# Group 0's data first, weights split beside the first bodies, and a steady order that begins elsewhere

## The diff under test

Each weight gets a view over the memory of its own low half, and its load lands there; the arrays lie in memory by partition. One semaphore for each weight counts landing (16), high half and low half. Loads are queued in another order, group 0's x and ctx near the front. The splitting stands inside the bodies -1 and 0 of ScalarE, VectorE and GpSimd, and TensorE waits for each weight's semaphore where a body before the loop uses it. The integer weights are no longer converted in a step of their own: the rounding and the subtraction read the integers. `sel` arrives as bf16. The body begins with the query projection of its own group, where that stood near the end of the body before; a few steps change places (the bank lists with them). The diff, cut:

```diff
+def beginning(k, first):
+
+    return isinstance(k, int) and k == first
 
...
+        landed_in, W = {}, {}
+        for n in names + ["d_gate", "d_up", "d_down"]:
+            rows_, cols_ = (NHC, D) if n == "d_down" else (NC, HID) if n[0] == "d" else (NC, D)
+            with nc.sbuf_tensor(f"{n}_landed", [P, rows_ * cols_], I32 if n[0] == "d" else F32) as x:
+                landed_in[n] = x
+            lo = sb(f"{n}_lo", [P, rows_, cols_], F32R)
+            W[n] = (sb(f"{n}_hi", [P, rows_, cols_], F32R), lo)
...
@@ -319,11 +311,11 @@
 
         @block.sync
         def _(sp):
-            def weight(i):
-                if i >= SLOTS:
-                    sp.wait_ge(w_ready, i - SLOTS + 1)
-                src = io[names[i]].rearrange("(c p) n -> p c n", p=P)
-                sp.dma_start(stage[i % SLOTS].rearrange("p (c n) -> p c n", c=NC), src).then_inc(w_staged[i % SLOTS], 16)
...
-
             def body(k):
 
                 n = group(k + 1)
-                u = group(k)
                 i = group(k - 2)
...
-                    mask(u)
-                if n is not None:
-                    load_x(n)
+                    mask(n)
                 if i is not None:
                     store(i)
 
-            for i in range(NW):
...
+            mask_set()
+            table(ident[:], "ident", ident_in)
+            load_x(0)
+            load_ctx(0)
+            weight("a_k")
+            weight("a_q")
+            table(rope[:], "rope", rope_in)
+            table(cols[:], "cols", cols_in)
+            weight("a_v")
+            weight("c_k")
+            table(decay[:], "decay", decay_in)
+            weight("a_gate")
+            bias_rows()
+            weight("a_out")
+            load_ctx(1)
+            load_x(1)
+            weight("c_v")
+            weight("b_k")
+            weight("b_r")
+            weight("b_v")
+            weight("c_q")
+            table(flat(sel).bitcast(I32), "sel", sel_in)
+            weight("c_out")
             sp.wait_ge(dve_const, NDVE_CONST)
-            stage_d_weights()
-            for k in range(FIRST, 0):
-                body(k)
-            body(0)
+            mask(0)
+            weight("d_gate")
+            weight("d_up")
+            weight("d_down")
+            mask(1)
...
 
+
+            def weights(u, *ns):
+                if not later(u):
+                    for n in ns:
+                        pe.wait_ge(w_at[n], LOW)
...
@@ -851,25 +870,46 @@
                 u = group(k)
                 j = group(k - 1)
                 i = group(k - 2)
-                if j is not None:
+                if u is not None:
+                    a_q(u)
+                if i is not None:
+                    c_o_T(i, 1)
+                if u is not None:
+                    a_q_lo(u)
+                if j is not None:
+                    b_key(j)
+                if i is not None:
+                    c_y_T(i)
+                if j is not None:
+                    b_key_lo(j)
+                if u is not None:
+                    a_k(u)
+                    a_k_lo(u)
+                if i is not None:
+                    c_out(i)
+                    c_out_lo(i)
+                if u is not None:
+                    a_q_T(u)
+                if j is not None:
+                    b_recept(j)
+                    b_recept_lo(j)
                     b_mix(j)
...
-                    a_gate(u)
+                    a_v(u)
+                    a_v_lo(u)
+                if i is not None:
+                    x3_T(i)
+                if u is not None:
                     a_gate_lo(u)
-                if i is not None:
-                    x3_T(i)
-                if u is not None:
-                    a_v(u)
                     a_scores(u, 0)
-                    a_v_lo(u)
                 if i is not None:
                     d_hidden(i, 0)
+                    d_hidden_lo(i, 0)
                 if j is not None:
                     c_x_T(j)
-                if i is not None:
-                    d_hidden_lo(i, 0)
                 if u is not None:
                     a_scores(u, 1)
...
@@ -926,15 +969,18 @@
                     c_less_max(j, 1)
                 if i is not None:
                     d_down(i, 3)
+                    d_down_lo(i, 3)
...
@@ -945,44 +991,15 @@
                     c_v_lo(u)
                 if j is not None:
                     c_attend(j, 1)
-                if n is not None:
-                    ctx_T(n)
-                    a_q(n)
-                if j is not None:
-                    c_o_T(j, 1)
-                if n is not None:
-                    a_q_lo(n)
-                if u is not None:
-                    b_key(u)
-                if j is not None:
-                    c_y_T(j)
-                if u is not None:
-                    b_key_lo(u)
-                if n is not None:
-                    a_k(n)
-                    a_k_lo(n)
-                if j is not None:
-                    c_out(j)
-                    c_out_lo(j)
-                if n is not None:
-                    a_q_T(n)
...
+            def weight_high(n):
+                act.wait_ge(w_at[n], LANDED)
+                if n == "a_v":
+                    act.wait_ge(w_centred, 3)
+                act.activation(flat(W[n][0]), landed(n), ACT.Copy, scale=SCALES.get(n, 1.0)).then_inc(w_at[n], 1)
+
             def body(k):
...
+                if beginning(k, 0):
+                    weight_high("a_gate")
+                    weight_high("a_out")
+                    act.wait_ge(cols_in, 16)
...
+                if beginning(k, 0):
+                    weight_high("c_v")
+                    act.wait_ge(v_zero, 1)
...
+                if beginning(k, 0):
+                    weight_high("b_k")
+                    weight_high("b_r")
+                    weight_high("b_v")
+                    weight_high("c_q")
+                    weight_high("c_out")
+                    weight_high("d_gate")
+                    weight_high("d_up")
                 if u is not None:
...
+                if beginning(k, 0):
+                    weight_high("d_down")
...
+                if beginning(k, -1):
+                    weight_high("a_k")
+                    weight_high("a_q")
+                    act.wait_ge(cols_in, 16)
+                    act.activation(bq4[:], cols[:, COL["bq"]:COL["bq"] + 2], ACT.Copy, scale=0.25).then_inc(act_const, 1)
+                    weight_high("c_k")
+                    weight_high("a_v")
                 if n is not None:
...
+            def weight_low(n):
+                hi, lo = W[n]
+                dve.wait_ge(w_at[n], HIGH)
+                if n in SCALES:
+                    dve.scalar_tensor_tensor(flat(lo), landed(n), SCALES[n], raw(flat(hi)), ALU.mult, ALU.subtract).then_inc(w_at[n], 1)
+                else:
+                    dve.tensor_tensor(flat(lo), landed(n), raw(flat(hi)), ALU.subtract).then_inc(w_at[n], 1)
 
...
+                if beginning(k, 0):
+                    dve.wait_ge(rope_in, 16)
...
+                if beginning(k, 0):
+                    weight_low("b_r")
...
+                if beginning(k, 0):
+                    weight_low("b_v")
+                    weight_low("c_q")
+                    weight_low("d_gate")
+                    weight_low("d_up")
                 if u is not None:
                     a_ssq(u)
                 if j is not None:
+                    c_max(j, 1, 3)
...
+                if beginning(k, 0):
+                    weight_low("d_down")
                 if u is not None:
                     a_sg(u)
...
+                if beginning(k, -1):
+                    weight_low("a_k")
+                    weight_centred()
+                    weight_low("a_v")
...
+                if beginning(k, 0):
+                    weight_low("a_q")
+                    weight_low("c_k")
+                    weight_low("a_gate")
+                if u is not None:
...
+                if beginning(k, 0):
+                    weight_low("c_v")
+                    weight_low("b_k")
+                    weight_low("c_out")
+                if u is not None:
```

More of the change, by code:

```diff
@@ L54 @@
 BANK_ITEMS = {
[L55 to L60, removed]
[6 rows of a table removed]
[5 rows of a table added]
+        ["ctx_T", -1]],
+    "bank4": [["k", 0], ["x3_T", 2], ["a_score7", 0], ["rough1", 1], ["max_T", 1], ["a_y_T", 0], ["c_score4", 1],
+        ["x1_T", 0], ["c_o1", 1]],
+    "bank5": [["key", 1], ["gate", 0], ["hidden0", 2], ["c_k", 0], ["c_score1", 1], ["a_out", 0], ["x_T", -1]],
+    "bank6": [["c_out", 2], ["k_T", 0], ["a_score6", 0], ["rough0", 1], ["rough7", 1], ["d_acc", 2]],
+    "bank7": [["q", 0], ["recept", 1], ["a_score0", 0], ["a_score4", 0], ["rough2", 1], ["hidden3", 2], ["c_score7", 1]],
 }
@@ L261, in build @@
         )
-        load = sem("load")
         decay_in = sem("decay_in")
[L264 to L268, removed]
+        w_at = {n: sem(f"{n}_at") for n in W}
```

(228 more changed lines are left out.)

91 lines of the change are left out of this document (15 added, 76 removed), and 11 rows, old and new, of the table BANK_ITEMS.

## The computation

```python
# layer 0, attention "a": retention over 16 heads of 16 channels, keys and values from ctx
sim = einsum('bhnd,bhsd->bhns', q, k) * decay_mask
ret = group_norm(einsum('bhns,bhsd->bhnd', sim, v))
x = x + (ret * silu(query @ g_w.T + g_b)) @ out_w.T + out_b
# layer 0, feed-forward "b": channels mixed with those of the token before
out = sigmoid(xr @ W_r.T) * (square(relu(xk @ W_k.T)) @ W_v.T)
# layer 1, attention "c": softmax over ctx, masked
attn = softmax(where(mask == 0, -1e9, Q @ K.T / 4)); x = x + attn @ V @ Wo.T + bo
# layer 1, feed-forward "d": gated, 768 hidden channels, integer weights times 1/127
```

## Baseline

| what | before |
|---|---|
| median of three runs | 1641.05 us |
| profiled execution | 1641.62 us, its span 1639.4 us |
| PE busy | 1511.2 us, 92% of the span |
| VectorE (DVE) busy | 1298.6 us, 79% |
| ScalarE (ACT) busy | 940.7 us, 57% |
| GpSimd (POOL) busy | 952.7 us, 58% |
| mean granted TensorE clock | 0.988 |

### Its profile

The page is one execution under the profiler, slowest core; times in us unless marked ns, Lnnn a source line. Parts: engine busy times, 40 slices in busy tenths (PEclk is TensorE's granted clock), DMA queues, the critical chain, the costliest instruction groups (busy, mean ns, idle before and its releaser), DMA issues.

```text
span 1639.4 us, 51842 instructions
## 1 busy us (share of the span) xinstructions
PE 1511.2 (92%) x18178; PEld 1400.0 (85%) x18178; DVE 1298.6 (79%) x2764; ACT 940.7 (57%) x1817; POOL 952.7 (58%) x1651
## 2 busy tenths in 40 slices
PE   0478999999999999999999999999999999999986
PEld 0367998999999899999999999999899999989975
DVE  5367888888888888888888888888888888888863
ACT  3134665655566665556666555565655556666553
POOL 3345665656565566656655665665566666556542
PEclk9888999999999999999999999999999999999999
DMA  6000000000000000000000000000000000000000
GB/s 203 13 14 8 21 19 19 6 19 19 13 19 19 19 6 19 19 13 19 19 19 9 17 19 13 19 19 19 13 13 19 13 19 19 19 14 11 7 8 14
DMA packets 33197, 33.50 MB, mean 20 GB/s; under 512 B 2384, under 2 KB 32784, under 8 KB 33040
## 3 DMA queue, kind: packets, MB, share of 16 engines
q1 hardware_dynamic: 33168, 33.11, 6.5%
HBM read 24.71 MB, written 8.39 MB: 20 GB/s over the span
## 4 chain that ended last, share of the span: by engine, by line
PE 59%; POOL 17%; issue 9%; DVE 7%; ACT 5%; DMA 1%; POOLq 1%; SPq 0%; DVEq 0%; ACTq 0%
PE bank L407 12%; PE bank L423 8%; PE bank L440 7%; PE bank L414 5%; PE bank L430 4%; PE bank L581 4%; PE bank L775 4%; PE bank L836 3%; POOL cd_t L1685 3%; PE bank L454 3%; DVE ab_p L1381 2%; POOL gn_var L1728 2%; PE bank L844 2%; POOL ab_p L1705 2%; PE bank L475 2%
## 5 line engine op out<-in xcount | busy, mean ns | idle before, releaser
L1130 ACT ACTIVATE cd_p<-bank,kcols 128x512 f32<-128x512 f32 x256 | 188.8, 778 | 26.2 <-PE bank L757 26.2
L1367 DVE TENSOR_TENSOR ab_p<-bank,decay 128x512 f32<-128x512 f32 x256 | 159.0, 684 | 50.2 <-PE bank L581 35.6
L1710 POOL TENSOR_TENSOR cd_qk<-cd_qk,q_hi 128x512 f32<-128x512 f32 x32 | 41.6, 1299 | 218.9 <-ACT cd_qk L1102 218.9
L1438 DVE TENSOR_REDUCE mx<-bank 128x4 f32<-128x512 f32 x256 | 158.7, 683 | 12.3 <-PE bank L715 12.3
L1739 POOL TENSOR_TENSOR h_lo<-cd_t,h_hi 128x256 fp32r<-128x256 f32 x192 | 139.4, 740 | 31.7 <-ACT h_hi L1145 30.6
L1749 POOL TENSOR_TENSOR cd_k_lo<-ab_qk,cd_k_hi 128x512 fp32r<-128x512 f32 x32 | 41.6, 1300 | 150.3 <-ACT cd_k_hi L1079 150.3
L1470 DVE SCALAR_TENSOR_TENSOR cd_t<-cd_t,bank 128x256 f32<-128x256 f32 x192 | 79.9, 416 | 42.0 <-ACT cd_t L1138 36.0
L836 PE MATMUL bank<-d_down_hi,h_hi 128*128 128x256 f32 x384 | 106.6, 299 | 2.6 <-DVE mx L1438 1.5
L407 PE MATMUL bank<-cd_x_hi,d_gate_hi 128*128 128x256 f32 x384 | 106.2, 299 | 1.6 <-ACT cd_x_hi L1005 1.6
L407 PE MATMUL bank<-cd_x_hi,d_up_lo 128*128 128x256 f32 x384 | 100.7, 283 | 0.0
L407 PE MATMUL bank<-cd_x_hi,d_up_hi 128*128 128x256 f32 x384 | 100.5, 283 | 0.0
(11 more groups left out here) (287 smaller groups left out, 5694.9 us busy)
## 6 DMA issues: line engine op xcount, KB each, us to landing
cin<-in_ctx SPq DMA_DIRECT2D x32, 256.0 KB, 2.7
xin<-in_x SPq DMA_DIRECT2D x32, 256.0 KB, 2.7
out_x<-cd_xb SPq DMA_DIRECT2D x32, 256.0 KB, 2.2
decay<-in_decay SPq DMA_DIRECT2D x1, 1024.0 KB, 7.0
bias<-in_bias SPq DMA_DIRECT2D x1, 512.0 KB, 4.0
ab_p<-in_sel SPq DMA_DIRECT2D x1, 512.0 KB, 4.9
cd_p<-in_d_gate SPq DMA_DIRECT2D x2, 256.0 KB, 2.9
cd_t<-in_d_up SPq DMA_DIRECT2D x2, 256.0 KB, 5.0
```

Of the source, the lines that this page charges most:

```text
L1130: act.activation(flat(CD.p[:, g]), bank[:], ACT.Exp, bias=kcols[:, s, 1:2], scale=kcols[:, s, 0:1]).then_inc(r.drained(f"c_score{4 * s + g ...
L1367: dve.tensor_tensor(AB.p[:, g].rearrange("k c a q -> k c (a q)"), bank[:].rearrange("k (c n) -> k c n", c=NC), decay[:].rearrange("k (c h) ...
L1438: dve.tensor_reduce(mx[:].rearrange("q (c g) s a -> q g s c a", g=4)[:, g, s], bank[:].rearrange("q (c a k) -> q c a k", c=NC, a=2), AX_X, ...
```

## On the chip

Faster: a run takes 3.3% less time than it did.

| what | before | after |
|---|---|---|
| median | 1641.45 us (4 runs, 1633.97 to 1642.22) | 1585.85 us (4 runs, 1583.75 to 1586.83) |
| ratio of the times | 1 | 0.967, 95% interval 0.9644 to 0.9695 |
| span of the profiled execution | 1639.4 us | 1584.9 us |
| PE busy | 1511.2 us, 92% | 1515.3 us, 96% |

A forecast was written before the change was run, and what follows sets the result against it. TensorE was taken as the bound after the start, busy 583.41 of 595 us in the steady stretch. 1641 less 25 us at the start and 6 in the steady bodies gave 1610 us, 8 times in 10 between 1590 and 1630.

The forecast's parts named there:

- 25 us from the head: Start of the kernel: first query projection at 14 instead of 50.51 us, 36 us earlier, less 10 to 12 given back.
- 6 from the bodies: Steady bodies: net gain in us over the run, from TensorE's lost wait before the x3 transpose, less newly opened waits.
- TensorE waits at the start for all the splitting: Start: TensorE does almost nothing before 48.56 us while every weight is loaded and split; first transpose then at about 11.
- 10 to 12 us would be given back in body 0: First group: late weight loads behind group 1's x, and low halves queued on VectorE, delay it by 10 to 12 us.
- The x3 transpose's wait goes: Steady bodies: 0.6 us wait for GpSimd mostly goes, transpose now behind the value projection; 15 us at most over the run.
- The moved order would open other waits: Steady bodies: the new step order opens some other TensorE waits, leaving 6 us net of 15 at most.
- the y transpose's wait: Steady bodies: TensorE's wait before the transpose of y, 8.2 us, stays.
- The way to end slower: Steady bodies: new order and bank rotation open a 1.2 us TensorE wait, 37 us over 31 bodies, about 1653; slower 0.05.

## Looking back

### Why the prediction was right in direction and too small

Forecast were 1610 us, between 1590 and 1630; measured were 1585.85 us, a ratio of 0.967. The main cause has two parts. First, TensorE starts at 9 instead of 48.6 us, because group 0's data are loaded first and the weights split beside the first bodies; 34.1 us of that are left at group 1's squared sums, one event of each group that VectorE takes once in a body. Second, each steady body takes 46.81 instead of 47.60 us, because TensorE no longer waits there for the normalised x3; that is 23.5 us over 30 bodies. The tail gave 3.1 us back. The forecast counted 25 us from the head and 6 from the bodies, and nothing for the tail: so the head gave 9 us more and the bodies 17.5 us more. These shares are those of two profiled executions; the kernel before varied by 8 us between executions.

- **TensorE waits at the start for all the splitting, and the change takes that wait away: right.** With the splitting put back ahead of the bodies, and x and ctx of group 1 loaded last, the squared sums of group 1 came at 106.1 us and the kernel took 1602 us; with those two loads moved alone they came at 82.7, against 86.2 in the changed kernel and 120.3 before. So the splitting beside the bodies is worth 23.4 us, landing places, order and layout of the loads and the shorter preparation of d's integers 14.2 us together, and the place of those two loads takes 3.5 us back. The first transpose was forecast at 11 us and came at 9.0.
- **Of a start 36 us earlier, 10 to 12 us would be given back in body 0 (the first group's), leaving 25: mis-sized.** From the first transpose to the squared sums of group 0 it took 30.5 instead of 26.3 us, and to those of group 1 it took 77.2 instead of 71.7 us. So 4 to 5.5 us were given back, and 34.1 were left. The mechanism was there: loads queued behind group 1's x, and ScalarE's rounding of d_up, a weight of the second feed-forward, stood in front of the attention output. Its size was not. Group 1's x was released at 21.7 us and not at 26. The loads from there to d_up were put at 16 us by the mean rate of the old start, 203 GB/s, a rate of loads that waited for staging buffers. They landed 13.2 us after the release, at up to 353 GB/s. With group 1's x and ctx loaded last, it took 27.3 us to the squared sums of group 0, so the held loads cost some 3 of the 4 us.
- **The x3 transpose's wait goes, "15 us at most": mis-sized, the larger miss.** Of this, 6 us net were counted, the rest being put down to other waits that would open; 23.5 were measured. First, 15.6 us were the waits of 25 bodies, and the run has 32: 20 us. Second, a wait costs TensorE more than the idle time shown. In the kernel before, the transpose began 1.27 us after the group of four products ahead of it (818.43 to 819.70 us), with 0.64 us of idle time shown. In the changed kernel it begins 0.48 us after such a group (821.42 to 821.90). The difference is 0.79 us, and the body became 0.785 us shorter. The missing 0.15 us is overlap of one matmul with the next: in the changed kernel the four products end at 822.06 by the profile's model, 0.16 us after the transpose has begun; behind the wait they had ended 0.63 us before. The Trainium skill, "TensorE: Matmul & The Clock Gate", section "Step-by-step: what each phase is for", says that a stream of matmuls hides the drain of each under the next, and that an isolated one cannot. The trace agrees in direction, with 0.79 us lost for 0.64 us shown idle.
- **The moved order would open other waits: it did not.** TensorE's named waits in the steady stretch fell from 23.8 to 7.3 us over 25 bodies, and the y transpose's wait, forecast to stay, stayed (8.2 before, 7.3 after; 2.5 with the x3 transpose moved alone). With the x3 transpose moved alone, in the kernel before, the body took 46.83 us and the kernel 1620 against 1635 us. So the other moves (the body begins elsewhere, with another order of PSUM banks) neither gave nor took anything that shows in the length of a body. By the times that one move gave 15 us and not 23.5; the kernel before was not traced beside it, and how much of 0.79 us a body it saved there stays open.
- **The way to end slower, a new wait of 1.2 us a body: not in this order, but close by.** With the x3 transpose put back ahead of the value projection in the changed kernel, the body took 47.88 us, 1.07 us longer, since ScalarE's list no longer matched TensorE's and a second wait opened (0.43 us for ScalarE beside 0.24 us for GpSimd).
- **The tail was taken as unchanged; it grew by 3.1 us, from 91.2 to 94.4.** Two other runs with the same steady order had tails of 92.0 and 91.7 us, and with the old order and the x3 transpose moved alone it was 93.3 us, so most of this may be the execution and not the change. That stays open.

### What to carry to other kernels

Load what the first tile needs first, and put the preparation of the rest beside the first tiles, before the step that needs it and no earlier; and let nothing that waits for a tile (here x of group 1) stand in a queue ahead of data that wait for nothing, though here that was worth 3 us in the trace and nothing that showed in the time. In a loop bound by TensorE, look for the one wait that repeats in each body and put work that is ready in front of it: eight matmuls moved forward brought the body to the same length as the whole new order. Price such a wait by the distance from start to start against the same pair without a wait, times all bodies, and move the partner steps on the other engines along with it.

### What the runs showed of the hardware

- A wait on TensorE cost 0.79 us where the profile shows 0.64 us idle, as told above; over 30 bodies that is 4.5 us which no list of waits names.
- The loads of the start moved 203 GB/s on average over 41 us in the kernel before, and 414 GB/s from 16 to 24 us with the weights landing in places of their own, every load queued and no buffer to wait for. Which of queueing, layout and size does it was not taken apart.
- In the changed kernel the granted clock fell within the stretch from 24 to 32 us, in which TensorE was busy only 2.96 of 8 us; it was 0.50 (1.2 GHz) from 32 to 48 us, and back at 0.99 only from 64 to 72 us. The earlier start is thus run in part at half the clock. So was the later one of the kernel before, from 80 to 96 us (stretch, its length, busy time of PE, PEld, DVE, ACT and POOL, granted clock, share and GB/s of DMA):

```profile
80.00:88.00 8.00, 3.99 (x16) 3.35 (x16) 3.43 (x8) 0.60 (x1) 3.07 (x9) 0.50 0.00 0
88.00:96.00 8.00, 4.82 (x22) 4.45 (x23) 4.07 (x12) 1.50 (x3) 2.19 (x5) 0.50 0.01 3
```

- The clock in the profile's rows is 1.00 from 8 to 16 us in the changed kernel, yet its first products of 256 columns start 0.21 us apart there, as they do from 34 to 35 us at 0.50, and 0.12 us apart after 16.4 us. Why is not shown.
